# Ahead of the first expert layer: routing's first steps by halves, 8 spare products for 18, a smaller first store of the combine weights

### Which function is being tuned?

```python
def _route(xf, router_w, correction_bias):              # E=64, G=8, K=8, TOPK_GROUP=4
    scores = jax.nn.sigmoid(xf @ router_w.T)             # T=2048 tokens x 64
    sfc = scores + correction_bias[None, :]
    top2, _ = jax.lax.top_k(sfc.reshape(T, G, E // G), 2)
    group_scores = top2.sum(-1)
    _, gidx = jax.lax.top_k(group_scores, TOPK_GROUP)    # best 4 groups, the other experts masked to 0
    ...
    _, tidx = jax.lax.top_k(masked, K)
    tw = jnp.take_along_axis(scores, tidx, axis=1)
    return tidx, tw / (tw.sum(-1, keepdims=True) + 1e-20) * SCALE

combine = jnp.zeros((T, E)).at[jnp.arange(T)[:, None], tidx].add(tw)
def body(acc, ew):
    wu, wd, c = ew                                       # wu 128 x 64, wd 64 x 128
    return acc + c[:, None] * (relu2(xf @ wu) @ wd), None
routed, _ = jax.lax.scan(body, jnp.zeros_like(xf), (up_w, down_w, combine.T))
shared = relu2(xf @ shared_up_w) @ shared_down_w
```

### Which lines change?

The sigmoid and the first VectorE steps (bias, group maxima and minima of four) are done for tokens 0 to 1023 and then for the others. 8 spare products are issued where there were 18. The first store takes only experts 2 to 7 (48 KB instead of 512 KB), the second pair's weights are loaded in two halves of the tokens, and the other rows are stored behind them, ahead of the loads of the third and fourth pair. VectorE waits for the second pair's weights by halves.

```diff
             sp.wait_ge(comb_T, NC)
-            sp.dma_start(sc_dram, scT[0:E0, :]).then_inc(st_sc, 16)
+            early = slice(2 * NPE, 2 * NCBUF)
+            sp.dma_start(sc_dram[early, :], scT[early, :]).then_inc(st_sc, 16)
             sp.wait_ge(st_sc, 16)
...
-            for pair in range(NPE, NCBUF):
+            for half in range(2):
+                part = slice(half * T // 2, (half + 1) * T // 2)
+                for e in range(2):
+                    sp.dma_start(cbw[e * I0:(e + 1) * I0, 1, part],
+                                 sc_dram[2 + e:3 + e, part].broadcast_to([I0, T // 2])).then_inc(ld_cb[half], 16)
+            sp.dma_start(sc_dram[2 * NCBUF:E0, :], scT[2 * NCBUF:E0, :]).then_inc(st_sc, 16)
+            for pair in range(2, NCBUF):
                 load_cb(pair, pair)
+            sp.wait_ge(st_sc, 32)
             sp.wait_ge(w0_lo, 2)
             load0(0, 2)
             for pair in range(NCBUF, 2 * GP):
-                sp.wait_ge(moe_prod, NC * (pair - NCBUF + 1))
+                sp.wait_ge(moe_prod, NC * (pair - NCBUF + 1) + (1 if pair == NCBUF else 0))
                 load_cb(pair % NCBUF, pair)
...
                 if n == 0:
-                    pe.wait_ge(sig_ready, 1)
+                    pe.wait_ge(sig_ready, 2)
...
-            spare(18, 0)
+            spare(8, 0)
             pe.wait_ge(comb_ready, 1)
...
-            act.wait_ge(lg_mm, NC)
-            a(scores.rearrange("p (b n) e -> p b (n e)", b=2), ps[:, 4:6, :], ACT.Sigmoid).then_inc(sig_ready, 1)
+            for half in range(2):
+                act.wait_ge(lg_mm, NC // 2 * (half + 1))
+                a(scores[:, NT // 2 * half:NT // 2 * (half + 1), :].rearrange("p n e -> p (n e)"), ps[:, 4 + half, :],
+                  ACT.Sigmoid).then_inc(sig_ready, 1)
...
-            dve.wait_ge(sig_ready, 1)
-            chain(v.tensor_tensor(sfc, scores, cbias[:, :].unsqueeze(1).broadcast_to([P, NT, E0]), ALU.add))
...
-            step(v.tensor_tensor(hi4, grp[:, :, 0:4], grp[:, :, 4:8], ALU.max))
-            step(v.tensor_tensor(lo4, grp[:, :, 0:4], grp[:, :, 4:8], ALU.min))
+            for half in range(2):
+                ts = slice(NT // 2 * half, NT // 2 * (half + 1))
+                gs_ = slice(NGT // 2 * half, NGT // 2 * (half + 1))
+                dve.wait_ge(sig_ready, half + 1)
+                chain(v.tensor_tensor(sfc[:, ts, :], scores[:, ts, :],
+                                      cbias[:, :].unsqueeze(1).broadcast_to([P, NT // 2, E0]), ALU.add))
+                step(v.tensor_tensor(hi4[:, gs_, :], grp[:, gs_, 0:4], grp[:, gs_, 4:8], ALU.max))
+                step(v.tensor_tensor(lo4[:, gs_, :], grp[:, gs_, 0:4], grp[:, gs_, 4:8], ALU.min))
...
+                elif first and pair == 1:
+                    if c % 2 == 0:
+                        dve.wait_ge(ld_cb[c // 2], 32)
                 elif c == 0:
-                    passed = 32 if pair % NCBUF < NPE else 0
-                    dve.wait_ge(ld_cb[pair % NCBUF], it * (32 * 2 * GP // NCBUF) + (32 * (pair // NCBUF + 1) - passed))
+                    dve.wait_ge(ld_cb[pair % NCBUF], it * (32 * 2 * GP // NCBUF) + 32 * (pair // NCBUF + 1))
```

### What does the profiler show before the change?

One profiled execution on the slowest core, in us unless ns is written; L12 is line 12 of the kernel. 1 busy time (PEld: TensorE's weight loads), 2 busy tenths in 40 slices (PEclk: granted clock), 3 DMA queues, 4 the chain that ended last, 5 costly groups with the idle time before them and its releaser, 6 DMA issues.

```text
span 1147.0 us, 18270 instructions
## 1 busy us (share of the span) xinstructions
PE 1071.9 (93%) x5699; PEld 595.5 (52%) x5699; DVE 897.1 (78%) x1786; ACT 746.7 (65%) x1098; POOL 247.2 (22%) x287
## 2 busy tenths in 40 slices
PE   7898888999999898899999999999979999999998
PEld 4333445777777432222222222223347888888886
DVE  6999985555654857999999999987547888887775
ACT  4885276888787234556667766787846666666664
POOL 0000005888889133311110011011110000000000
PEclk9999999999999998999999999999988999999999
DMA  6000017999982623310000000000002112101001
GB/s 184 1 0 1 1 51 161 217 221 223 205 181 57 144 53 65 59 49 2 2 2 1 2 2 2 1 2 1 2 1 103 65 65 65 47 22 61 0 1 37
DMA packets 40366, 67.63 MB, mean 59 GB/s; under 512 B 14810, under 2 KB 31354, under 8 KB 34810
## 3 DMA queue, kind: packets, MB, share of 16 engines
q1 hardware_dynamic: 40290, 66.61, 24.4%
HBM read 63.35 MB, written 3.11 MB: 58 GB/s over the span
## 4 chain that ended last, share of the span: by engine, by line
PE 60%; DVE 26%; ACT 5%; issue 5%; POOL 2%; DMA 1%; SPq 0%; POOLq 0%; DVEq 0%; ACTq 0%
PE ps L1067 10%; PE ps L1069 10%; PE ps L1068 10%; PE ps L1294 9%; DVE arena_b L2228 8%; PE ps L1230 7%; DVE arena_b L1931 3%; PE ps L1277 3%; PE ps L838 3%; POOL parts L777 2%; PE ps L1243 2%; DVE arena_b L2153 1%; ACT arena_b L1692 1%; DVE arena_b L2235 1%; ACT parts L1625 1%
## 5 line engine op out<-in xcount | busy, mean ns | idle before, releaser
L1692 ACT ACTIVATE arena_b<-ps 128x1024 f32<-128x1024 f32 (+3 forms) x320 | 272.8, 894 | 136.3 <-PE ps L1277 134.8
L1067 PE MATMUL ps<-parts 128*128 128x512 f32 x640 | 253.1, 395 | 11.2 <-POOL parts L777 8.7
L1069 PE MATMUL ps<-parts 128*128 128x512 f32 x640 | 250.0, 391 | 0.0
L1068 PE MATMUL ps<-parts 128*128 128x512 f32 x640 | 249.8, 390 | 0.0
L2228 DVE TENSOR_REDUCE arena_b<-ps 128x1 f32<-128x512 f32 x384 | 237.8, 681 | 7.1 <-PE ps L1230 5.8
L1230 PE MATMUL ps<-arena_a 48*128 48x128 bf16 (+5 forms) x832 | 185.0, 310 | 18.2 <-DVE arena_b L2228 9.6
L777 POOL TENSOR_TENSOR parts<-arena_b,parts 128x512 fp32r<-128x512 f32 x128 | 166.5, 1310 | 30.1 <-ACT parts L1625 25.3
L1230 PEld LDWEIGHTS ps<-arena_a 48*128 48x128 bf16 (+1 forms) x832 | 60.2, 94 | 204.6 <-DVE arena_b L2228 132.1
L1294 PE MATMUL ps<-arena_b 128*32 128x512 f32 (+3 forms) x1280 | 152.0, 547 | 1.1 <-POOL arena_b L821 0.6
L1067 PEld LDWEIGHTS ps<-parts 128*128 128x128 f32 x640 | 120.5, 188 | 48.3 <-POOL parts L777 20.2
L2153 DVE SCALAR_TENSOR_TENSOR arena_b<-ps,arena_a 128x512 f32<-128x512 f32 x128 | 86.9, 688 | 74.6 <-PE ps L1069 69.8
(11 more groups left out here) (311 smaller groups left out, 1104.5 us busy)
## 6 DMA issues: line engine op xcount, KB each, us to landing
arena_a<-root_weights SPq DMA_DIRECT2D x62, 512.0 KB, 8.9
arena_b<-expert_weights SPq DMA_DIRECT2D x7, 1024.0 KB, 6.3
arena_a<-q_parts SPq DMA_DIRECT2D x36, 64.0 KB
wslot<-in_L_ffn_up_w SPq DMA_DIRECT2D x8, 256.0 KB, 8.4
wslot<-in_L_ffn_down_w SPq DMA_DIRECT2D x8, 256.0 KB, 10.0
wslot<-in_L_ffn_w_gate SPq DMA_DIRECT2D x8, 256.0 KB, 2.7
wslot<-in_L_ffn_w_up SPq DMA_DIRECT2D x8, 256.0 KB, 3.0
wslot<-in_L_ffn_w_down SPq DMA_DIRECT2D x8, 256.0 KB, 3.8
```

Source lines behind the costliest of these rows:

```text
L1067: mm(bank, w(0), x(0), start=start, stop=False)
L1068: mm(bank, w(0), x(1), start=False, stop=False)
L1069: return mm(bank, w(1), x(0), start=False, stop=stop)
L1692: a(probs[:, s % 2, 2 * pair:2 * pair + 2, off:CW], ps[:, 2 + 2 * pair:4 + 2 * pair, off:CW], ACT.Exp, scale=scale).then_inc(p2_exp, 1)
```

### What were the times without the change?

| | us |
|---|---|
| time, median of 3 | 1149.88 (1149.51 to 1150.43) |
| the profiled execution's own time | 1148.7 |
| its span in the trace | 1147.0 |
| TensorE, busy | 1071.9 (93% of the span) |
| VectorE, busy | 897.1 (78%) |
| ScalarE, busy | 746.7 (65%) |
| GpSimd, busy | 247.2 (22%) |
| DMA queues, share of 16 engines' span | 24.8% |
| layer 0's logits to the first expert product | about 146 to 180 in the span |
| layer 0's routed experts | about 180 to 370 in the span |

### What was expected?

Two chains were taken to bound the stretch: routing and spare products up to the first product, store and broadcast load up to the fifth unit. Gains of 2.5 + 2.8 = 5.3 us gave 1144.6 us, range 1142.8 to 1147.4.

### Did it help?

The edit hardly moved the run time (-0.31%).

The changed kernel takes 1146.91 us (median of 20 runs, 1142.71 to 1151.08), the kernel before on the same chip 1150.47 us (20 runs, 1146.52 to 1155.48). The ratio is 0.9969 with a 95% interval of 0.9958 to 0.9981: a gain of 0.31%, or 3.6 us (2.2 to 4.8). The profiled execution took 1142.71 us, the shortest of the 20, and its span is 1141.0 us (1147.0 before), so the two spans differ by more than the medians do.

What follows compares the result with a forecast made beforehand.

Steps and rivals of the forecast that it cites:

- Routing by halves: Sigmoid and first VectorE steps overlap by halves of the tokens, bringing routing's end forward by about 1.2 us, to 171.4.
- The 8 spares: Ten fewer spare products ahead of the transposes: TensorE arrives at about 171.2 us and they no longer hold anything.
- The first product: Transposes and first up product start some 2.5 us earlier, out of a possible 3.2.
- Pricing a spare: Spare products on TensorE ahead of the transposes, taken at 0.32 us on average, 5.75 us over 18.
- The small store: First store of combine weights, cut to 48 KB: about 2.2 us, where the store took 4.21 before.
- The second pair's weights: Weights for the fifth unit arrive about 6.5 us earlier, summed as 2.5 + 2.0 + 2.0.
- half loads of about 4.5 us: Broadcast load for the fifth unit done in halves: about 4.5 us each, where the load took 6.55 before.
- The wait ahead of the fifth unit: VectorE's 4.80 us idle for the broadcast load goes, as the unit itself is ready only some 2.5 us earlier.
- the second chain's term: Store and broadcast load leading to the fifth unit: 2.8 us gained, out of 3.5 us of TensorE cost.
- 1.7 us for TensorE's lower clock behind the wait: Clock loss on TensorE behind the fifth unit's wait, 0.23 x 7.5 = 1.7 us, most of it counted as cost.
- a possible wait behind the late store: Late store ahead of the third pair's load may make that pair wait a little; 2.8 of 3.5 us taken.
- The expert loop: Loop behind the fifth unit is bound by TensorE, so the 5.3 us gain should last to the end.

### Why was the prediction right, and which of its terms were not?

The main cause of the gain: the stream of broadcast loads that feeds the experts starts earlier, 25.55 us behind the last logits product instead of 30.25, and from that start to the point where the expert loop finds its steady pace, at the 21st unit, 30.7 to 31.9 us pass in every trace. The fifth unit is the first that needs the second pair's weights from DRAM; the 17th needs the fifth pair's, the 21st the sixth pair's. The first broadcast loads, before and after (start, length of the issues, SyncE):

```profile
181.43 3.69 SPq L618 DMA_DIRECT2D arena_a<-root_weights  x6
```
```profile
176.64 2.39 SPq L625 DMA_DIRECT2D arena_a<-root_weights  x4
```

In traces, in us, counted from the end of the router's logits products:

| kernel | logits to first product | logits to first broadcast load | logits to 21st unit | first load to 21st unit |
|---|---|---|---|---|
| before | 29.81 | 30.25 | 60.95 | 30.70 |
| routing and spares changed alone | 26.68 | 27.35 | 58.08 | 30.73 |
| store and loads changed alone | 29.81 | 28.44 | 59.15 | 30.71 |
| whole change | 26.67 | 25.55 | 56.73 | 31.18 |
| whole change, but the fifth pair's load ahead of the expert weights' | 27.64 | 26.22 | 58.04 | 31.82 |
| whole change, but 416 KB of the late store moved behind the sixth pair's load | 26.68 | 25.55 | 57.48 | 31.93 |
| whole change, but 18 spares | 28.12 | 26.76 | 57.45 | 30.69 |
| whole change, but sigmoid undivided | 29.81 | 28.26 | 58.98 | 30.72 |

In five of eight the 21st unit stands 30.7 us behind the first broadcast load; in the three in which VectorE waits 2 us or more for the fifth or sixth pair's load it stands 31.2 to 31.9 us behind it. With the old store the fifth unit waits (4.80 us before) and TensorE's pace then takes 23.6 us to the 21st; with the new one that wait is gone and a shorter one comes at the 17th unit (2.07 us in the whole change). That both ways come to the same 30.7 us is seen in the traces and not explained by any run. In the whole change the gain at the 21st unit is 60.95 less 56.73, 4.22 us, of which 3.1 stand at the first product and 1.1 behind it; of the 4.70 us by which the loads start earlier, 0.48 was lost on the way.

Point by point:

- Forecast: a shorter time, 1144.6 us, a gain of 5.3 us counted from the 1149.88 us of three runs. Measured: 1146.91 us, 3.6 us (2.2 to 4.8) under the kernel before. The direction held. The range held with 0.5 us to spare at its upper end, 1147.4; the sum was too high by half, and 5.3 lies outside the measured interval.
- Routing by halves was to end 1.2 us earlier: 1.4 to 1.5 us in the traces (172.68 to 171.19). The 8 spares were to be over at about 171.2, ahead of routing's end. Ten spares of 0.32 us taken from 174.67 give 171.5, which would still have been behind the 171.4 forecast for routing; measured, they were over at 170.73, and TensorE idled 0.52 us.
- The first product was to come 2.5 us earlier: 3.1 us in the two traces, but that pair flatters. In the profiled execution before, TensorE's granted clock over the spares and what stood around them was 0.71, and 18 spares took 5.75 us; with 18 spares back in the changed kernel they took 4.06 at full clock, and the first product came only 1.45 us later than with 8. Pricing a spare at 5.75/18 = 0.32 us took a low-clock stretch for the normal price (at full clock 4.06/18 = 0.23). In the traces the clock fell among the spares or transposes in the kernel before, with the store part alone, with the weights' load moved and with the sigmoid undivided; it did not in the changed kernel, with routing and spares alone, with 18 spares put back, or with the late store cut. Each kernel has one trace, so that this changes from execution to execution of one kernel is not shown; the mean granted clock of the changed kernel's 20 executions runs from 0.976 to 0.985. The Trainium skill, "TensorE: Matmul & The Clock Gate", section "What's actually happening", says that the number of products that run before the clock rises is run-variable for one and the same kernel. The traces here show a spread of that kind between kernels only, the 4.06 and 5.75 us for the same 18 products. Routing and spares changed alone brought 1.8 us (0.8 to 3.0).
- The small store was put at 2.2 us: from its issue to the first load behind it are 2.42 us (174.22 to 176.64), against 4.23 for 512 KB. The Trainium skill, "DMA: Bandwidth & Descriptors", section "Anatomy of one DMA — SWDGE (gpsimd) path", gives a fixed part of about 2.0 us beside a part that grows with the bytes, fitted on another issuing path; the 2.42 us for 48 KB agree with a fixed part of that size. By that fit's 436 GB/s the 512 KB would have taken about 3.2 us (an estimate), and here they took 4.23, which decides.
- The second pair's weights were to come 6.5 us earlier (2.5 from the earlier start, 2.0 from the store, 2.0 from half loads of about 4.5 us): the first half landed 4.7 us behind its first issue, at 181.3 us, against 188.51 for the whole pair before, 7.2 us earlier. The wait ahead of the fifth unit went as forecast, but not by the forecast's own figures, as 6.5 less 2.5 is 4.0 and the wait was 4.80: the unit was not ready so early, and without the wait for a load it waits 2.75 us for TensorE.
- The step that failed is the second chain's term, 2.8 us taken out of 3.5. Its 1.7 us for TensorE's lower clock behind the wait were no loss at all: with routing and spares alone the same 16 units, from the fifth to the 21st, took 23.54 us at a clock of 1.00, before 23.60 at 0.93; at the full clock TensorE idled 2.11, 0.42 and 0.39 us in that stretch instead of 1.80 once. And what the vanished wait gave, it did not keep: the lead was 5.25 us at the 16th unit, the forecast sum by chance (3.23 at the first unit and 2.02 behind it, where 2.5 and 2.8 were forecast), and 4.31 at the 21st, since the fifth pair's load landed late. From the first to the 21st unit the whole change gained 31.14 less 30.06, 1.1 us, where 2.8 were forecast.
- The forecast named a possible wait behind the late store, at the third pair's load. It came at the fifth pair's, and by the runs the late store is not its cause: with 416 of its 448 KB moved behind the sixth pair's load the wait was 2.78 us instead of 2.07, the fourth pair's last load landed 18.1 us behind the first broadcast load instead of 18.4, and the DMA engines were as busy (1.06) at 232 GB/s as at 287 with it. With the fifth pair's load moved ahead of the expert weights' the wait went to the 21st unit, again 2.07 us. The DMA engines are full (share 1.00) for the 26 us between the first broadcast load and the 17th unit's start, but they were so before the change, too, and then the fifth pair's load landed 24.2 us behind the first broadcast load and not 26.0. Where these 1.8 us come from stays open.
- The expert loop was to keep the gain to the end. From the 21st unit on it did: 4.31 us at the 21st unit, 4.38 at layer 0's last product.
- TensorE's clock, staying low through the transposes and the first 40 or so expert products for 8 us, was named as the strongest way to a slower kernel. In one execution, with the sigmoid undivided, all 16 transposes did run low, 3.62 us instead of 1.94; it recovered ahead of the expert products, so it costs some 1.7 us there and not 8.

Why 3.6 us were measured and not the 4.3 of the traces: both lie in the interval. The pair of traces sets an execution with the clock low among the spares against one without; how often it falls there in either kernel is open, as each has one profile. Whether loading by halves does anything beside the smaller store was not tried alone. As an estimate, a whole pair's load landing 7.08 us behind its first issue, as before, would have come at 183.72 in the changed kernel, 0.5 us behind the fifth unit's start at 183.25. Taken alone, the store part brings at the 21st unit as much as its first load comes earlier (1.80 and 1.81 us); on top of routing and spares it brings 1.35 us of 1.80.

### What carries over to other kernels?

A wait that is taken away gives only what the next limit allows: here 4.80 us of waiting went, and 1.1 us were left at the 21st unit. Where the DMA engines are full from a stream's first load on, measure from that load to the point where the pace is steady, price a change by how much earlier the stream starts, and look for the load that will be waited for next. Take the price of filler products from a stretch at full clock (0.23 us here, 0.32 where the clock had fallen among them), and look at more than one execution before a low-clock stretch goes into a sum. A lower clock can cost nothing where the engine would have idled otherwise (23.60 us at 0.93 against 23.54 at 1.00): compare the length of the stretch, not the engine's busy time.

### What did the hardware show beyond that?

A store of 448 KB to DRAM went through beside broadcast loads that already kept the DMA engines full: 287 GB/s with it, 232 with 416 KB of it moved away, at the same busy share of 1.06. And an issue can itself take long: SyncE's first load for the fifth pair, issued at 186.32 us in the changed kernel, with the DMA engines full, held SyncE for 2.75 us, where the first four broadcast loads took 2.39 us to issue together. That the loads ahead of it are what holds it is not shown by a run of its own.

```profile
186.32 2.75 SPq L619 DMA_DIRECT2D arena_a<-root_weights  x1
```
